# Two attention layers on one core: reciprocals of the softmax sums spread in four transfers ahead of the maximum rows, and another tail

**Profile.** The page is one execution under the profiler, slowest core; times in us unless marked ns, Lnnn a source line. Parts: engine busy times, 40 slices in busy tenths (PEclk is TensorE's granted clock), DMA queues, the critical chain, the costliest instruction groups (busy, mean ns, idle before and its releaser), DMA issues.

```text
span 210.9 us, 3456 instructions
## 1 busy us (share of the span) xinstructions
PE 181.2 (86%) x1295; PEld 100.2 (47%) x1295; DVE 134.3 (64%) x200; ACT 103.1 (49%) x137; POOL 126.0 (60%) x79
## 2 busy tenths in 40 slices
PE   7797999999997786998987994999949989995473
PEld 4444753674365421675245731576315653672332
DVE  3799894699387821499639870399605993065443
ACT  4485773684566405296077512576035850690001
POOL 3443198848508995299934999079970999603000
PEclk9999999999999996799999999699979999999679
DMA  6453000400014000320014100150001500110111
GB/s 166 144 112 79 0 0 5 100 2 3 1 48 102 5 0 13 82 55 3 0 26 99 29 0 6 34 115 2 0 16 39 149 3 12 32 56 0 40 63 50
DMA packets 8896, 8.90 MB, mean 42 GB/s; under 512 B 1656, under 2 KB 5936, under 8 KB 8880
## 3 DMA queue, kind: packets, MB, share of 16 engines
q1 hardware_dynamic: 7648, 7.90, 15.3%
q10 hardware_dynamic: 1232, 0.79, 1.3%
HBM read 1.58 MB, written 1.05 MB: 12 GB/s over the span
## 4 chain that ended last, share of the span: by engine, by line
POOL 41%; issue 22%; PE 15%; DVE 12%; SPq 4%; DMA 3%; POOLq 1%; ACT 0%; DVEq 0%; ACTq 0%
POOL prob_sum L322 34%; PE ps_both L853 6%; DVE part_max L583 5%; SPq L256 4%; POOL xs L331 3%; POOL attn L328 3%; DMA rden<-block_rden 2%; DMA xs<-x_dram 1%; POOLq L52 1%; DVE prob_sum L613 1%; PE ps_scores L821 1%; PE ps_max L778 1%; PE ps_scores L837 1%; DVE block_rden L621 1%; PE ps_scores L823 1%
## 5 line engine op out<-in xcount | busy, mean ns | idle before, releaser
L322 POOL TENSOR_TENSOR prob_sum<-prob_sum,probs 128x1024 f32<-128x1024 f32 x41 | 100.5, 2457 | 20.7 <-DVE prob_sum L613 17.6
L448 ACT ACTIVATE probs<-ps_scores 128x1024 f32<-128x1024 f32 x62 | 63.0, 1026 | 21.9 <-PE ps_scores L838 12.7
L853 PE MATMUL ps_both<-probs,vals 128*64 128x512 f32 x224 | 55.0, 625 | 0.0
L583 DVE TENSOR_REDUCE part_max<-ps_max 128x2 f32<-128x1024 f32 x32 | 39.1, 1221 | 11.4 <-PE ps_max L779 11.3
L853 PEld LDWEIGHTS ps_both<-probs,vals 128*64 128x64 f32 x224 | 15.1, 142 | 28.2 <-issue 26.7
L328 POOL TENSOR_TENSOR attn<-attn,rden 128x512 f32<-128x512 f32 x5 | 7.1, 1419 | 34.1 <-DMA rden<-block_rden 34.1
L583 DVE TENSOR_REDUCE part_max<-ps_both 128x2 f32<-128x1024 f32 x21 | 25.6, 1220 | 2.3 <-PE ps_both L779 2.3
L837 PE MATMUL ps_scores<-q_row,ones_r 64*128 64x512 f32 x62 | 24.5, 395 | 0.5 <-ACT q_row L430 0.5
L838 PE MATMUL ps_scores<-q_row,ones_r 64*128 64x512 f32 x62 | 24.5, 396 | 0.0
L379 ACT ACTIVATE h<-xs,shift,gain 128x512 f32<-128x512 f32 x7 | 5.7, 811 | 34.6 <-DVE shift L550 34.6
L757 PE MATMUL ps_scores<-h,layer 64*128 64x512 f32 x16 | 10.9, 764 | 10.1 <-ACT h L379 9.7
(11 more groups left out here) (161 smaller groups left out, 411.5 us busy)
## 6 DMA issues: line engine op xcount, KB each, us to landing
cross<-front SPq DMA_DIRECT2D x16, 128.0 KB, 2.3
cross<-back SPq DMA_DIRECT2D x16, 128.0 KB, 2.3
rden<-block_rden SPq DMA_DIRECT2D x46, 32.0 KB, 1.9
xs<-x_dram SPq DMA_DIRECT2D x4, 256.0 KB, 4.4
out_dram<-xs SPq DMA_DIRECT2D x3, 256.0 KB, 2.0
rden<-block_rden ACTq DMA_DIRECT2D x10, 32.0 KB, 1.9
q_row<-max_rows SPq DMA_DIRECT2D x14, 2.0 KB
layer<-layers_dram SPq DMA_DIRECT2D x1, 194.5 KB, 2.7
```

Of the source, the lines that this page charges most:

```text
L322: pool.tensor_tensor(total[:, :], total[:, :], probs[t][:, :], ALU.add).then_inc(added, 1)
L448: act.activation(probs[t][:, :], scores_buffer(u, t)[:, :], ACT.Exp, scale=SCALE).then_inc(exp_done, 1)
L583: dve.tensor_reduce(part_max[u % 2][:, at:at + 2 * JS + 1:2 * JS], ps[:, :].rearrange("p (g n) -> p g n", g=2), AX.X, ALU.max, negate=True ...
L853: mm = pe.matmul(ps_attn[half * C:(half + 1) * C, :], v, probs[t][:, cols], start=(t == 0), stop=(t == TILES - 1))
```

**Timings so far.**

| | us |
|---|---|
| median of 3 runs | 213.41 (212.4 to 216.33) |
| profiled execution, time | 212.74 |
| profiled execution, span in the trace | 210.9 |

**Reference program.**

```python
h = group_norm(x, 32 groups) * w + b
q, k, v = Wq @ h + bq, Wk @ h + bk, Wv @ h + bv        # per position, 64 channels
scores  = q.T @ k * 64 ** -0.5                         # 1024 x 1024
attn    = softmax(scores, axis=-1)                     # over the 1024 keys
x       = x + (Wo @ (attn @ v) + bo)
```

**Change tried.** The sums of a unit are laid out as four quarters of 256 columns on 32 partitions each (`quarter_rden`), where they were eight blocks of 128 columns in `block_rden`. Four transfers spread them, all on SyncE's queue; they stand ahead of `place_rows` in rounds 1 to 6 (`LAST` is 7). The last unit keeps the old layout. TensorE's `project` moves behind values 6, GpSimd's `finish` behind its addition 6. In the last unit VectorE makes all additions of tiles 2 to 6, and the denominators of unit 6 are computed at the end of round 6.

```diff
-    TAIL_ADDS = (4, 1)
+    TAIL_ADDS = (4, 0)
...
+        quarter_rden = sb("quarter_rden", [P, HALF // 2])
...
-        def rden_of(i):
-            rows = block_rden[QUARTER * (i // 2) + i % 2:QUARTER * (i // 2 + 1):2, :]
-            return rows.unsqueeze(1).broadcast_to([QUARTER // 2, 2 * C // QUARTER, P])
+        def rden_of(q):
+            return quarter_rden[quarter(q), :].unsqueeze(1).broadcast_to([QUARTER, C // QUARTER, HALF // 2])
...
-                for i in range(TILES if u in (0, LAST - 1) else TILES - 2):
-                    n, j = divmod(i, JS)
-                    sp.dma_start(rden[n * C:(n + 1) * C, j * P:(j + 1) * P], rden_of(i)).then_inc(rden_in, 16)
+                for q in range(4):
+                    n, k = divmod(q, 2)
+                    sp.dma_start(rden[n * C:(n + 1) * C, k * HALF // 2:(k + 1) * HALF // 2], rden_of(q)).then_inc(rden_in, 16)
...
             for w in range(UNITS):
+                if 0 < w < LAST:
+                    spread_rden(w - 1)
                 if w + 1 < UNITS:
                     place_rows(w + 1)
-                if w:
+                if w == LAST:
                     spread_rden(w - 1)
...
-                    if t == 5 and 0 < w < LAST - 1:
+                    if t == 6 and 0 < w < LAST - 1:
                         finish(w - 1)
...
-            def spread_rden(u):
-                act.wait_ge(rden_done, u + 1)
-                act.wait_ge(normed, u)
-                for i in range(TILES - 2, TILES):
-                    n, j = divmod(i, JS)
-                    act.dma_start(rden[n * C:(n + 1) * C, j * P:(j + 1) * P], rden_of(i)).then_inc(rden_in, 16)
...
-                if 1 < w < LAST:
-                    spread_rden(w - 1)
...
             def reciprocal(u):
-                sums = ps_misc[:, 0:P] if u < LAST - 1 else ps_max[:, HALF:HALF + P]
                 dve.wait_ge(den_mm, u + 1)
                 if u:
-                    dve.wait_ge(rden_in, 128 * u)
-                dve.reciprocal(block_rden[:, :], sums).then_inc(rden_done, 1)
+                    dve.wait_ge(rden_in, 64 * u)
+                if u < LAST:
+                    dve.reciprocal(quarter_rden[:, :], ps_misc[:, 0:HALF // 2]).then_inc(rden_done, 1)
+                else:
+                    dve.reciprocal(block_rden[:, :], ps_max[:, HALF:HALF + P]).then_inc(rden_done, 1)
...
             pair_tail(LAST - 1)
+            add_tail(LAST - 1)
+            reciprocal(LAST - 1)
             finish_tail(LAST - 2)
-            add_tail(LAST - 1)
             first_add(LAST)
-            add_late(3)
-            add_late(4)
-            reciprocal(LAST - 1)
-            add_late(5)
-            add_late(6)
+            for t in range(2, TILES - 1):
+                add_late(t)
             finish_tail(LAST - 1)
             reciprocal(LAST)
...
             def denominators(u):
-                if u == 0:
-                    pe.wait_ge(parity_set, 2)
                 if u == LAST - 1:
                     pe.wait_ge(tail_added, 1)
                 else:
                     pe.wait_ge(added, POOL_ADDS * (u + 1))
-                if u == LAST - 1:
-                    pe.wait_ge(exp_done, TILES * LAST + 6)
-                    sums = ps_max[:, HALF:HALF + P]
-                else:
-                    sums = ps_misc[:, 0:P]
-                block_sums(sums, prob_sum[u % 2], True, True).then_inc(den_mm, 1)
+                for q in range(4):
+                    mm = pe.matmul(ps_misc[quarter(q), 0:HALF // 2], ones[:, 0:QUARTER],
+                                   prob_sum[u % 2][:, q * HALF // 2:(q + 1) * HALF // 2], start=True, stop=True)
+                mm.then_inc(den_mm, 1)
...
                 values(w, 4)
-                values(w, 5)
                 if w:
                     pe.wait_ge(rden_done, w)
                 turn_max(w + 1)
+                values(w, 5)
+                values(w, 6)
                 if prep:
                     project(w + 2)
-                values(w, 6)
+                pe.wait_ge(max_staged, w + 2)
                 if prep:
-                    pe.wait_ge(max_staged, w + 2)
                     project_v(w + 2)
                 values(w, 7)
+                if w == LAST - 1:
+                    denominators(w)
 
             for t in range(TILES):
                 scores(LAST, t)
-            pe.wait_ge(max_staged, UNITS)
+            pe.wait_ge(rden_done, LAST)
             values(LAST, 0)
             values(LAST, 1)
-            denominators(LAST - 1)
             values(LAST, 2)
             values(LAST, 3)
             denominators_last()
```

More of the change, by code:

```diff
@@ L325, in finish @@
                 a = attn[u % 2]
-                pool.wait_ge(rden_in, 128 * (u + 1))
+                pool.wait_ge(rden_in, 64 * (u + 1))
                 pool.wait_ge(attn_copied, u + 1)
@@ L646, in add_late @@
                 dve.wait_ge(exp_done, TILES * LAST + t + 1)
-                if t == 3:
-                    dve.wait_ge(added, added_count(LAST, 2))
+                if t == 2:
+                    dve.wait_ge(first_added, UNITS)
                 else:
-                    dve.wait_ge(late_added, t - 3)
+                    dve.wait_ge(late_added, t - 2)
                 dve.tensor_tensor(total[:, :], total[:, :], probs[t][:, :], ALU.add).then_inc(late_added, 1)
@@ L654, in finish_tail @@
                 a, n = attn[u % 2], u - LAST + 3
-                dve.wait_ge(rden_in, 128 * (u + 1))
+                dve.wait_ge(rden_in, 64 * (u + 1))
                 dve.wait_ge(attn_copied, u + 1)
@@ L893, in denominators_last @@
             def denominators_last():
-                pe.wait_ge(rden_done, LAST)
-                pe.wait_ge(late_added, TILES - 4)
+                pe.wait_ge(parity_set, 2)
+                pe.wait_ge(late_added, TILES - 3)
                 block_sums(ps_max[:, HALF:HALF + P], prob_sum[LAST % 2], True, False)
```

**Effect.** Run time went down by 15.1%.

The changed kernel takes 180.43 us (180.29 to 180.96, 4 runs) where the kernel before, run beside it, took 212.91 us: a ratio of 0.849 (0.845 to 0.853), 32.5 us less. The profiled spans are 178.5 and 210.9 us. The kernel before was measured again in two later sets of runs and took 213.48 and 214.38 us there, so a difference of 1.5 us between kernels of different sets is no larger than what separates the sets.

The account below looks back on a forecast made before the run. The prediction took a loop through GpSimd and the DMA queue to bound rounds 2 to 5: 213.4 less 18 (rounds) and 8 (tail) gives 187, plus 2 for stretched GpSimd additions makes 189 us, range 183 to 197.

Parts of the forecast that it names:

- a loop that bounds rounds 2 to 5: Rounds 2 to 5: loop through GpSimd and the DMA queue, not TensorE, sets about 25.5 us each; the change opens it.
- the freed rounds last about 21 us: Rounds 2 to 5 with the loop open: about 21 us each, 4 x 4.5 = 18 us saved.
- a further 0.95 us for the wide reciprocal: Reciprocal of doubled width, on the way to the affine step: another 0.95 us counted.
- TensorE's sums of a unit were said to shrink: TensorE's denominators: said to shrink, with no size given.
- The 2 us added: Added to 187 us for GpSimd additions stretching beside VectorE, GpSimd being busy some 18 us of each 21.
- Round 6 was taken as unchanged: Round 6, which prepares no unit: some 19 us before the change; no saving there entered the sum.
- the tail's own edits save 8 us: Tail of 28.9 us: GpSimd's late addition dropped, unit 6's reciprocals before the last scores; 8 us saved.

**Why the prediction was right in kind and 9 us short.**

The main cause of the 32.5 us is an ordering loop that the change opens. In the kernel before, the transfers that spread the reciprocals stood behind the placing of the next unit's maximum rows in SyncE's queue. ScalarE copies these rows out only after it has computed the normalisation of the unit after next; that needs a root on GpSimd; the root stood behind GpSimd's final step (multiplication by the reciprocals, residual addition) and five additions; and the final step waited for the spread reciprocals. This ring took 25.0 us a turn, while TensorE needs 20.1 us for a round, the stretch from one unit's first exponential to the next unit's. With the change rounds 2 to 5 take 80.3 us where they took 101.9; with its two moves undone, the transfers behind the rows and the final step one addition earlier, they took 92.3 us and the kernel 199.5 us instead of 180.4. The kernels that differ in these rounds (turns and rounds are from one trace each):

| kernel | transfers against rows | additions between final step and root | us per turn | rounds 2 to 5, us | kernel, us |
|---|---|---|---|---|---|
| before | behind, 6 + 2 | 5 | 25.0 | 101.9 | 213.5 |
| before, final step later | behind, 6 + 2 | 4 | 22.7 | 91.1 | 203.2 |
| changed, both moves undone | behind, 4 | 5 | 23.4 | 92.3 | 199.5 |
| changed, rows first | behind, 4 | 4 | 20.9 | 82.5 | 186.9 |
| before, transfers ahead | ahead, 6 + 2 | 5 | 21.3 | 85.2 | 194.2 |
| changed, final step earlier | ahead, 4 | 5 | 20.1 | 80.4 | 182.2 |
| changed | ahead, 4 | 4 | 20.1 | 80.3 | 180.4 |

(6 + 2 are six transfers on SyncE's queue and two on ScalarE's; the two stay behind the normalisation in every kernel that has them.) While the ring is closed, one addition is worth 2.3 to 2.5 us a turn, and four transfers instead of eight, all on one queue, 1.6 to 1.8 (these pairs also differ in the reciprocal's width and in TensorE's order, and what these give by themselves was not measured). Once the transfers stand ahead of the rows in the changed kernel, the same addition is worth nothing in rounds 2 to 5 and only shows in round 6 (1.6 us there, 1.8 in the kernel's time). So the gains are no sum over edits: undone alone in the changed kernel the two moves cost 1.8 and 6.5 us, undone together 19.1. On the kernel before, the order in the queue alone gave 19.3 us and the final step's place alone 10.3.

The forecast was 189 us with a range of 183 to 197; measured were 180.4 us, below the range. Its steps, one by one:

- That GpSimd, the root and the transfers form a loop that bounds rounds 2 to 5, and that it opens, was right; undoing both moves brought it back.
- The step that failed is the size of what follows: that the freed rounds last about 21 us, for 18 us saved. They fell to 20.07 us, 21.7 us saved. The forecast took 19.8 us from round 1, which the loop did not touch, and counted a further 0.95 us for the wide reciprocal; the two make 20.75. The reciprocal does cost 0.8 us more (1.75 against 0.95), but what it delays, the normalisation, now has slack. In round 4 the normalisation ends at 115.95 us, and TensorE comes to the projection at 117.02 from its value matmuls without a gap. TensorE is busy 20.0 of the 20.1 us of such a round, so its own work sets the round and the reciprocal's length does not.
- TensorE's sums of a unit were said to shrink, without a price. They went from sixteen matmuls to eight of twice the columns and took 0.64 us both times, and round 1 went from 19.8 to 20.1 us.
- The 2 us added because GpSimd's additions would stretch beside VectorE had the wrong sign. They became shorter, from 2457 to 2378 ns. In the changed kernel GpSimd waits in the rounds until VectorE's first addition has ended, so that they no longer overlap, and that addition takes 1.22 us every round, where it had taken 1.67 to 2.63 us in rounds 3 to 6.
- Round 6 was taken as unchanged; it gave 1.0 us.
- That the tail's own edits save 8 us was right in size: putting the old end back into the changed kernel cost 7.8 us. But the tail from the first exponential of unit 7 shrank by 10.2 us. The forecast left out that the queue order reaches into it: with the transfers behind the rows, unit 5's reciprocals came 3.6 us after that exponential and held VectorE; now they are there before it. The old end behind the new rounds took 27.1 us instead of 28.9, so the new rounds account for 1.8 of the 2.2 us.

Together: 3.7 us in rounds 2 to 5, 2 for the additions, 1.0 in round 6 and 2.2 in the tail, less 0.4 us lost at the start, make 8.5 of the 8.6 us between the forecast 189 and 180.4.

TensorE's lower clock looks like a cause in the profile before and was a symptom in the rounds. It dropped to 1.2 GHz behind the 2.85 us waits of three of the four rounds and stayed up in the fourth, round 3. Yet the ring's turns are 24.7, 24.9, 24.9 and 25.5 us, and the one that spans round 3, 24.9, is not the shortest: the ring does not pass through the slowed matmuls. With the waits gone the clock read 1.00 throughout. In the tail the clock did count: with the old end on the changed kernel it fell behind a wait of 3.99 us, and the last sixteen value matmuls took 3.41 us, where the same matmuls took 1.90 at full clock in the kernel before with only the transfers moved ahead.

The Trainium skill, "Perfetto Trace Analysis", section "Optimization Strategy", says to take the engine one wants busy, find its gaps and determine which semaphore ends them. The traces bear this out: TensorE's gap ahead of each projection, 2.85 us in three rounds and 1.11 in the fourth, ended with the normalisation, and following that back leads around the ring.

**What to carry to other kernels.**

When a wait returns every round at the same place, follow it until it meets itself, add up that ring, and compare it with the busiest engine's work per round. Over several rounds, one takes no less than the larger of the two: it took 20.1 us, TensorE's work, in the changed kernel, but 21.3 us where additions on VectorE and GpSimd still held each other up. While the ring is the larger, a wait off it is a symptom, and an edit on it is worth its length only until the ring falls below the other. In an in-order queue, put what depends on early data ahead of what depends on late data; here moving one call past another in SyncE's queue of the kernel before, with nothing else changed, gave 19 us of 213. When an instruction of a last stage is placed ahead of other work on the bound engine, check its slack: with unit 6's denominators ahead of unit 7's scores, round 6 of the changed kernel took 6.7 us longer once GpSimd was late, as it was with both moves undone.

**What the runs showed of the hardware.**

- Additions of two f32 tiles in SBUF on VectorE and on GpSimd disturb each other. VectorE's of 128x1024 took 1.22 us alone and 3.13 us when it met GpSimd's; GpSimd's of 128x512 took 1.29 us alone and 2.14 to 2.32 us. In the meetings read here the one that started first kept its time. With both moves undone VectorE began at 109.37 us and took 1.22 us, and GpSimd's addition, begun at 109.41, took 2.32. In the kernel before with the transfers ahead, an addition of GpSimd's ran from 85.01 to 87.42 us, and VectorE's, begun at 85.36, ended at 88.49. VectorE's maximum reductions, which read PSUM, kept 1.21 to 1.23 us beside GpSimd's additions, and these kept 2.4. The Trainium skill, "GPSIMD Engine Reference", section "Key points", says that GpSimd shares its SBUF interfaces with VectorE and contends with VectorE instructions that have two SBUF inputs; the trace agrees.
- A transfer within SBUF in the rounds cost its queue 0.63 us of issue whether it wrote 32 KB (six in 3.81 us) or 64 KB (four in 2.53 us), and the median from issue to landing went from 1.9 to 2.1 us: half as many transfers of twice the size cost half the queue's time.
- TensorE's clock read 0.50 behind a wait of 2.85 us in three rounds, and stayed at 1.00 behind a wait of 1.11 us in round 3 of the same kernel. In the tail of the kernel before with the transfers ahead it stayed at 1.00 behind a wait of 3.78 us, so the length of the wait alone does not tell whether it falls:

```profile
184.39 1.09 PE L908 MATMUL ps_max<-block_rden,const_sb 128*64 128x128 f32 x16 [3.78 <-DVE block_rden L623]
```
